# A two-tap gated convolution recast as three half-width products over two batches, in a decoder layer on one core

## The edit

The two-tap convolution is rewritten for pairs of output columns. With W0 and W1 the taps, three products are formed on half the columns: m0 = W0 (x[2i-1] - x[2i]), m1 = (W0 + W1) x[2i], m2 = W1 (x[2i+1] - x[2i]); the even output is m0 + m1 and the odd one m1 + m2. The half columns of two batches stand side by side, so a matmul still has 512 columns, and `finish` takes two passes of two batches instead of four of one. In a group each product runs through its four channel blocks before the next begins, the middle one, m1, first and with a signal of its own; VectorE adds m1 to both outputs when it comes and then m0 and m2, each time over 1024 elements. The three weight sets and their parts (1.5 MB a group) are made once by GpSimd during the attention, one group per four of its head slots, stored to DRAM, and loaded ready-made by each pass. The inputs' differences and parts are made at the end of each output projection. The feed-forward tiles run one per group, from the sixth group on, in the same pass, with the last ones in the next projection or at the end.

```diff
+        def load_taps(sp, w):
+            sp.dma_start(taps[:], conv_w[bass.ds(w, 1), :, :, :].rearrange("a p (t c) n -> p (a t) (c n)", t=2))\
+                .then_inc(taps_in, DMA)
...
+                                     wide[:].rearrange("p v a n -> p (v a n)").bitcast(F32)).then_inc(wide_out, DMA)
+                        if not last:
+                            load_taps(sp, it + 1)
 
                 for k in range(4):
                     slot(0, k, first=True)
@@ -361,9 +383,9 @@
                     slot(LAST, k, last=True)
...
+                def tap_parts(w):
+
+                    pool.wait_ge(taps_in, w * DMA + DMA)
+                    pool.wait_ge(wide_out, w * DMA + DMA)
+                    pool.sem_inc(waited, 1)
+                    hi, lo = wide[:, 0:3:2, 0, :], wide[:, 0:3:2, 1, :]
+                    nc.gpsimd.tensor_copy(hi, taps[:]).then_inc(taps_hi, 1)
+                    pool.wait_ge(taps_hi, w + 1)
+                    nc.gpsimd.tensor_tensor(lo, taps[:], hi.bitcast(F32), ALU.subtract).then_inc(taps_lo, 1)
+
+                def both_parts(w):
+
+                    hi, lo = wide[:, 1, 0, :], wide[:, 1, 1, :]
+                    nc.gpsimd.tensor_tensor(both[:], taps[:, 0, :], taps[:, 1, :], ALU.add).then_inc(both_made, 1)
+                    pool.wait_ge(both_made, w + 1)
+                    pool.sem_inc(waited, 1)
+                    nc.gpsimd.tensor_copy(hi, both[:]).then_inc(both_hi, 1)
+                    pool.wait_ge(both_hi, w + 1)
+                    pool.wait_ge(taps_lo, w + 1)
+                    nc.gpsimd.tensor_tensor(lo, both[:], hi.bitcast(F32), ALU.subtract).then_inc(wide_made, 1)
+
...
-                def load_w(w):
-                    sp.dma_start(raw[w % 2][:], conv_w[w % CONVS]).then_inc(raw_in[w % 2], DMA)
...
+                def load_w(n):
+                    sp.dma_start(cw[n % 2][:].rearrange("p v a c n -> p (v a c n)").bitcast(F32), cw_scr[n % CONVS])\
+                        .then_inc(cw_in[n % 2], DMA)
...
+                        m, g = s // 4, s % 4
+                        if p * CONVS + s + 2 < 2 * CONVS and s + 2 < CONVS:
+
+                            sp.wait_ge(conv_full, p * CONVS + s + 1)
+                            load_w(p * CONVS + s + 2)
+                        if p == 0 and s == 1:
...
-                def lo_w(w, i):
-
-                    pool.wait_ge(w_hi, w + 1)
-                    G.tensor_tensor(cwl[i % 4][:], raw[i % 2][:], cwh[i % 4][:].bitcast(F32), ALU.subtract).then_inc(w_lo, 1)
...
+                def last_term(p, c):
+
+                    for pos in (8 + c, 12 + c):
...
+                        pool.wait_ge(tanh_made, KC)
+                    G.tensor_tensor(tmp[c][:, 1, :].rearrange("p (b i) -> p b i", b=2), x1[:, :, c, 2:F + 1:2],
+                                    x1[:, :, c, 1:F + 1:2], ALU.subtract).then_inc(wx_last, 1)
...
+                def high_parts(p, c):
+
+                    if p == 1:
+                        act.wait_ge(conv_full, CONVS)
+                    act.wait_ge(normed, place["wo", p, 12 + c] + 1 + RING)
+                    act.wait_ge(pad_made, p + 1)
+                    A.copy(wx[1][0][:, c, :, :], x1[:, :, c, 1:F + 1:2]).then_inc(wx_hi, 1)
+                    for v, made in ((0, wx_first), (2, wx_last)):
+                        act.wait_ge(made, p * KC + c + 1)
+                        A.copy(wx[v][0][:, c, :, :], tmp[c][:, v // 2, :].rearrange("p (b i) -> p b i", b=2)).then_inc(wx_hi, 1)
...
-                def turn(b, first=False, last=False):
-                    for m in range(KC):
...
-                                ffn_tile(b - 1, 2 * m + j, ffn_row(b - 1))
-                        for g in range(4):
...
-                                    turned(b - 1, 2 * m + 2 + j)
...
+                def convs(p):
+                    for s in range(CONVS):
+                        n = p * CONVS + s
+                        ffn_part(p, s)
+                        if s < 2:
+                            pe.wait_ge(wo_out, p * TILES + TILES - 1 + s)
+                        else:
+                            pe.wait_ge(gate_in, n - 1)
+                        pe.wait_ge(cw_in[n % 2], (n // 2 + 1) * DMA)
+                        into = (mem["pair"][s % 2][:, 0:HALF], bank[4 + s % 2], mem["pair"][s % 2][:, HALF:2 * HALF])
+                        for v in (1, 0, 2):
                             for c in range(KC):
-                                if w == 0:
-                                    pe.wait_ge(x1_lo, b * KC + c + 1)
-                                mm = product3(nc, bank[2 + g], [
-                                    (cwh[w % 4][:, tap * KC + c, :], cwl[w % 4][:, tap * KC + c, :],
-                                     x1h[:, c, tap:tap + F], x1l[:, c, tap:tap + F])
-                                    for tap in range(2)], c == 0, c == KC - 1)
-                            mm.then_inc(conv_full, 1)
-                    if not last:
-                        wo_stage(b + 1, wo_row(b + 1), True)
...
+                def ffn_part(p, s):
+                    if 0 <= s - 3 < TILES:
+                        rounded(p, s - 3)
+                    if s >= 5:
+                        out_of_ffn(p, s - 5)
+
+                def first_term(p, c):
+
+                    for pos in (8 + c, 12 + c):
...
+                    V.tensor_tensor(tmp[c][:, 0, :].rearrange("p (b i) -> p b i", b=2), x1[:, :, c, 0:F:2],
+                                    x1[:, :, c, 1:F + 1:2], ALU.subtract).then_inc(wx_first, 1)
+
+                def low_parts(p, c):
+                    n = p * KC + c
+                    dve.wait_ge(wx_hi, 3 * n + 1)
+                    V.tensor_tensor(wx[1][1][:, c, :, :], x1[:, :, c, 1:F + 1:2], wx[1][0][:, c, :, :].bitcast(F32), ALU.subtract)
+                    dve.wait_ge(wx_first, n + 1)
+                    for i, v in enumerate((0, 2)):
+                        dve.wait_ge(wx_hi, 3 * n + 2 + i)
+                        low = V.tensor_tensor(wx[v][1][:, c, :, :], tmp[c][:, v // 2, :].rearrange("p (b i) -> p b i", b=2),
+                                              wx[v][0][:, c, :, :].bitcast(F32), ALU.subtract)
+                    low.then_inc(wx_made, 1)
...
-                            dve.wait_ge(c_in[g], cells * DMA + DMA)
-                            V.tensor_tensor(gin[g][:], bank[2 + g], gin[g][:], ALU.add).then_inc(gate_in, 1)
...
+                def convs(p):
+                    for s in range(CONVS):
+                        m, g = s // 4, s % 4
+                        both = gin[:, g, :, :].rearrange("p b (i e) -> p b i e", e=2)
+                        dve.wait_ge(conv_mid, p * CONVS + s + 1)
+                        dve.wait_ge(c_in[g], (p * KC + m + 1) * DMA)
+                        steps.done(V.tensor_tensor(
+                            both, bank[4 + s % 2].rearrange("p (b i a) -> p b i a", b=2, a=1).broadcast_to([P, 2, HF, 2]),
+                            both, ALU.add))
+                        dve.wait_ge(conv_full, p * CONVS + s + 1)
+                        V.tensor_tensor(both, mem["pair"][s % 2][:].rearrange("p (e b i) -> p b i e", e=2, b=2), both,
+                                        ALU.add).then_inc(gate_in, 1)
+                        if g == 2:
```

More of the change, by code:

```diff
@@ L652, in done, with finish, wo_tile, ffn_tile @@
         self.engine.wait_ge(self.sem, self.base + self.n)
-def finish(nc, mem, us_scr, r_scr, on_scr, norm, late, x_nat, ctx_in, wo_b, conv_w, conv_b, z0, tern_t, ffn_b, act_scale, out):
+def finish(nc, mem, us_scr, r_scr, on_scr, cw_scr, norm, late, x_nat, ctx_in, wo_b, conv_b, z0, tern_t, ffn_b, act_scale, out):
     TT = S // P
+    HF = F // 2
     GATES = (0, 2, 3, 1)
     CONVS = 4 * KC
-    CHUNKS = 2 * KC
+    TILES = 2 * TT
     RING = 4
-    DC = 2 * HEADS * HALF // P
-    LAST = B - 1
+    WO_BANKS = (0, 1, 4, 2, 3, 5)
+    ORDER = (tuple(range(TILES)), (0, 1, 2, 4, 5, 6, 3, 8, 9, 7, 10, 11, 12, 13, 14, 15))
+    FFN_AFTER = ({}, {1: 16, 3: 17, 5: 18, 7: 19, 8: 20})
+    FFN_SLOT = ({}, {0: 16, 2: 17, 5: 18, 7: 19, 9: 20, 10: 21})
+    X_AT = {2: 9, 6: 12, 7: 10, 9: 13, 10: 11, 11: 14, 14: 15}
+    def wo_tile(pos):
+        return pos // 4 % 2, pos % 4 + (KC if pos < 8 else 0)
+    def ffn_tile(q):
+        return q % 2, q // 4 + (KC if q % 4 < 2 else 0)
+    def ffn_of(bi, t):
+        return 4 * (t % KC) + (0 if t >= KC else 2) + bi
+    place = {}
+    def takes(*key):
+        place[key] = len(place)
+    for p in range(2):
+        for i, pos in enumerate(ORDER[p]):
+            takes("wo", p, pos)
+            if i in FFN_AFTER[p]:
+                takes("ffn", p - 1, FFN_AFTER[p][i] - 5)
+        for s in range(CONVS + (5 if p else 0)):
+            if s < CONVS and s % 4 >= 2:
+                for bi in range(2):
+                    takes("ch"[s % 4 - 2], p, s // 4, bi)
+            if s >= 5:
+                takes("ffn", p, s - 5)
+    added = {(0, pos): pos for pos in range(TILES)}
```

(244 more changed lines are left out.)

543 lines of the change are left out of this document (207 added, 336 removed).

## The computation

```python
# x (4, 1024, 512); ctx (4, 2048, 512); z0 (4, 1024, 1)
# 1. attention: q, k, v each through two linear maps; 32 heads of 16; softmax; output map
x = layernorm(x + attention(x) @ wo.T + wo_b)
# 2. gated two-tap convolution; the rows of x are its channels, the first 512 enter it
z1h, z1c = x[:, :512], x[:, 512:]                  # channels are rows of x
xp   = concat([z0[:, :512], z1h], axis=2)          # pad one column ahead
conv = conv1d(xp, weight)                          # weight (2048, 512, 2): W0*x[i-1] + W1*x[i]
it, ot, gt, ft = split(ctx + conv + bias, 4, axis=1)
ct = sigmoid(ft) * concat([z0[:, 512:], z1c], 2)[:, :, :-1] + sigmoid(it) * tanh(gt)
ht = sigmoid(ot) * tanh(ct)
x = layernorm(x + concat([ht, ct], axis=1))
# 3. ternary product
x_int = clip(round(x / act_scale), -127, 127)
x = layernorm(x + (x_int * act_scale) @ (ternary - 1).T + ffn_b)
```

## Where the time went without the edit

| What | Value |
|---|---|
| Median of three runs | 2329.92 us |
| The profiled execution's own time | 2322.11 us |
| Span of the profiled execution | 2320.4 us |
| Mean granted clock of TensorE, share of full speed | 0.97 |
| Busy: TensorE, VectorE, ScalarE, GpSimd | 2196.6, 1666.1, 1378.5, 527.1 us |
| First matmul of the output projection | 1735.08 us from the span's start |
| VectorE's maxima in the attention (1024 elements each) | 1024 times 1219 ns, idle before them 140.8 us, almost all ended by TensorE |

### Its profile

How to read it: one execution, slowest core, us unless ns; L and a number is a source line. 1 busy time by engine, 2 the same in 40 slices (tenths; PEclk the granted TensorE clock), 3 DMA queues, 4 the chain that set the end, 5 groups by cost and what they waited for, 6 DMA issues and landing times. The chain is left out here.

```text
span 2320.4 us, 41687 instructions
## 1 busy us (share of the span) xinstructions
PE 2196.6 (95%) x11688; PEld 1261.3 (54%) x11688; DVE 1666.1 (72%) x1709; ACT 1378.5 (59%) x2501; POOL 527.1 (23%) x942
## 2 busy tenths in 40 slices
PE   8999987999999999999999999999987989889895
PEld 4788873444444444444444444444436867667673
DVE  3333337888999999999999999999934456756564
ACT  0112112877888888888888888888873434444343
POOL 0000000011111111111111111111116566755654
PEclk9999995999999999999999999999998999999997
DMA  4355536434444454444544544445445534435331
GB/s 150 107 165 154 153 115 77 82 91 97 97 95 102 86 101 97 94 98 91 104 95 92 98 98 91 103 87 101 84 150 171 197 121 168 163 131 181 100 132 46
DMA packets 207248, 264.91 MB, mean 114 GB/s; under 512 B 106448, under 2 KB 106448, under 8 KB 201040
## 3 DMA queue, kind: packets, MB, share of 16 engines
q1 hardware_dynamic: 207184, 264.14, 45.8%
HBM read 185.90 MB, written 76.02 MB: 113 GB/s over the span
## 5 line engine op out<-in xcount | busy, mean ns | idle before, releaser
L488 DVE TENSOR_REDUCE neg_max<-psum 128x1 f32<-128x1024 f32 x1024 | 1204.8, 1219 | 140.8 <-PE psum L376 140.7
L468 ACT ACTIVATE probs<-psum 128x512 f32<-128x512 f32 x2048 | 1065.9, 605 | 312.0 <-PE psum L394 311.5
L394 PE MATMUL psum<-q_op,k_op 50*128 50x512 f32 x2048 | 757.6, 451 | 7.3 <-ACT probs L468 5.2
L394 PEld LDWEIGHTS psum<-q_op,k_op 50*128 50x128 f32 x2048 | 355.0, 192 | 584.6 <-ACT probs L468 574.6
L376 PE MATMUL psum<-k_op,q_op 48*128 48x512 f32 x2048 | 630.8, 488 | 21.8 <-DMA k_op<-qk_parts_dram 14.3
L403 PE MATMUL psum<-probs,v_op 128*32 128x512 f32 x4096 | 547.3, 606 | 1.6
L376 PEld LDWEIGHTS psum<-k_op,q_op 48*128 48x128 f32 x2048 | 388.9, 315 | 51.1 <-DVE neg_max L488 19.1
L535 POOL CAST neg_max_parts<-neg_max 128x8 fp32r<-128x8 f32 x128 | 24.2, 189 | 911.6 <-DVE neg_max L488 911.6
L149 PE MATMUL psum<-x_hi,conv_w_hi 128*128 128x512 f32 x512 | 211.3, 413 | 11.6 <-DVE x_lo L1165 11.6
L149 PE MATMUL psum<-x_lo,conv_w_hi 128*128 128x512 f32 x512 | 205.8, 402 | 0.0
L149 PE MATMUL psum<-x_hi,conv_w_lo 128*128 128x512 f32 x512 | 205.6, 402 | 0.0
(11 more groups left out here) (93 smaller groups left out, 1916.6 us busy)
## 6 DMA issues: line engine op xcount, KB each, us to landing
q_op<-qk_parts_dram SPq DMA_DIRECT2D x384, 128.0 KB, 3.7
qk_parts_dram<-qk_parts SPq DMA_DIRECT2D x128, 256.0 KB, 3.1
conv_w_raw<-in_conv_w_dram SPq DMA_DIRECT2D x64, 512.0 KB, 3.3
k_op<-qk_parts_dram SPq DMA_DIRECT2D x384, 64.0 KB, 3.6
attended_dram<-out SPq DMA_DIRECT2D x64, 256.0 KB, 2.1
attended_parts_dram<-o_parts SPq DMA_DIRECT2D x128, 128.0 KB, 2.1
gate_in<-in_ctx_dram SPq DMA_DIRECT2D x64, 256.0 KB, 3.5
x_block<-in_x_t_dram SPq DMA_DIRECT2D x8, 1024.0 KB, 6.4
```

The lines of the kernel that those rows point to most:

```text
L394: nc.tensor.matmul(s2_bank[cell % RING], kop[i][r, j // 2, n // 2 * P:(n // 2 + 1) * P], qop[i][r, j // 2, j % 2 * HALF:(j % 2 + 1) * HALF ...
L468: nc.scalar.activation(probs[n % DEEP][:, j, :], s2_bank[cell % RING], ACT.Exp, scale=SCALE).then_inc(exp_done, 1)
L488: nc.vector.tensor_reduce(mx[b][:, t:t + 1], s1_bank[t % 2][:], AX_X, ALU.max, negate=True).then_inc(maxed, 1)
```

## Timing with the edit

Run time went down by 3.5%.

The changed kernel took 2247.9 us, the median of four runs (2243.46 to 2249.76), against 2328.43 us before: a ratio of 0.9653, 95% interval 0.9631 to 0.9675, 80.5 us faster. The forecast was 2225 us with a range of 2180 to 2280.

A forecast was written before the change was run, and what follows sets the result against it. TensorE was taken to set the pace, with VectorE stalling it in every third group of four. Sum: 1735 + 44 + 11 + 162 + 60 + 11 + 162 + 30 = 2215 us span, plus about 10: 2225 us, range 2180 to 2280.

The forecast's parts named there:

- The worth of the matmuls: Last stage: TensorE sets the pace at 0.227 us a matmul, so 384 fewer convolution matmuls are worth 87 us.
- hand-overs: Last stage: of the last 585 us matmuls fill 465; the other 120 us were counted as hand-overs.
- The weight work that leaves the stage: Last stage: GpSimd loses 64 subtractions of 2.4 us, ScalarE 64 casts of 1.04 us; neither was TensorE's limit.
- The weight work under the attention: Attention: GpSimd gets an estimated 7 us per four heads, at no cost, since VectorE's reductions fill that stage.
- VectorE's share: Convolution groups: evictions 1.25 us each, 80 us instead of 44; VectorE needs 14 us in every third of four, stalling TensorE.
- the 162 us of the sum: Each convolution pass: 16 groups, five of them without a feed-forward tile, take 162 us.
- The sum: Whole profiled span: 1735 us before the change acts plus the later stage's terms gives 2215 us.
- the first projection: First output projection, at the last stage's start: 44 us, as 16 x 2.7.
- the second projection: Second output projection, between the convolution passes: 60 us, including the feed-forward tails.
- the end: After the second convolution pass: the last tiles take 30 us.
- The two input transforms: After each output projection: building the convolution's inputs adds 11 us each time.
- The way to slower: Convolution groups: 1.5 MB weight transfers and VectorE's bursts stretch them to 15 us, about 2345 us; chance of slower 0.03.

## Review

### Why the prediction was right in size and wrong in its account

The main cause of the 80 us is two things that give most of it only together: a quarter fewer convolution matmuls (1152 instead of 1536), and the splitting of the convolution's weights taken out of the last stage. In the kernel before, cutting the matmuls alone to the new count (three of four channel blocks) brought 23 us, making the weight work alone light (rounding and splitting only an eighth of each weight tile) 30 us, and both 91 us. The changed kernel has both and brought 80.5. With its matmuls alone put back to 1536 it lost 51 us of last stage; its weight splits were not put back, so their share is read from the kernel before.

| Last stage (from the first output-projection matmul to the end), us | 1536 convolution matmuls | 1152 convolution matmuls |
|---|---|---|
| Kernel before, weights split in the stage | 585.3 | 547.2 |
| Kernel before, weight work light | 552.4 | 481.0 |
| Changed kernel | 550.6 | 499.6 |

- **The worth of the matmuls.** The prediction took 384 fewer matmuls to be worth 87 us, because TensorE sets the pace. The spacing of 0.227 us was right, and TensorE's busy time fell by 85.3 us. But that this time would come off the end by itself was wrong. With the matmuls put back the changed kernel's stage grew by 51 us; with the matmuls cut in the kernel before it fell by 38 us, and TensorE's idle time rose from 77 to 121 us. The 120 us called hand-overs were misread too: TensorE was idle for 77 us of them, and the rest holds 128 transposes and matmuls at a lower granted clock (0.93 on average).
- **The weight work that leaves the stage.** The prediction said that ScalarE's and GpSimd's splits were not TensorE's limit. This is the step that failed: it named the in-order queues that the splits share with the norms and gave them no price. The splits cost 33 us at the old matmul count and 66 us (547.2 - 481.0) at the new one. Of these 66 us, 51 are TensorE's idle time and 15 its busy time, at a granted clock of 0.89 with the splits and 0.93 without most of them. With the matmuls cut and the splits left in, TensorE waited 75.6 us for ScalarE's copies of the turned integer tiles (45.8 with light splits), 11.8 us for transfers of the projection's inputs (none) and 9.0 us for GpSimd's low weight parts (none). Which part of the price is queue order and which is VectorE's operations stretched by GpSimd (last section) was not separated.
- **The weight work under the attention.** It was expected to cost nothing there, at 7 us of GpSimd per four heads. It took 6.6 us, and the cost held as far as it can be read: VectorE's 1024 maxima took 1219 ns each before and after, idle before them 140.8 and 141.4 us, and the last key-by-query matmul came at 1700.5 us, where it came at 1699.1 to 1705.7 us in four kernels without that work.
- **VectorE's share.** The prediction let VectorE's bursts stretch a group from 9.5 to 11 us. Evictions took 1.22 us against 1.25 estimated. A pass of 16 groups took 167.4 us, 10.5 a group, and 12.2 with 48 matmuls, where TensorE hardly waits. That this is close to the 162 us of the sum is partly luck. VectorE worked 6.8 us a group, not 9. The burst of gate products behind the third group of four does hold TensorE up, but by no more than 1.9 us a time: at 1935.79 us a feed-forward matmul starts, 1.91 us late, behind a run of VectorE that began with those products at 1927.32. Of the 13 and 15 us that TensorE was idle in the two passes, about 4 each were waits for the last input parts at the start, and 4.4 each for ScalarE's rounded copy of the first feed-forward tile. One more VectorE operation of 1.2 us in every group of the changed kernel, 39 us in all, left its ratio at 0.9657 beside 0.9653, so it is not VectorE's total.
- **The sum.** It gave a span of 2215 us, against 2247.9. The differences: the stage's late start +13; the first projection 50 instead of 44, its first 7.7 us at a granted clock of 0.78; the two convolution passes 167.4 instead of 162 each, +11; the second projection with the wait behind the groups 64 instead of 60; the end 35 instead of 30. The two input transforms were 9.7 and 5.8 us of waiting instead of 11 each, -7, with the rest of their wait inside the passes. Together +33. That the number fell into the range is in part luck: it rests on the splits leaving together with the matmuls, to which the prediction gave no price. The matmuls alone brought the kernel before 23 us, which would make about 2305 us and lie outside the range.
- **The late start** is not the change's: a fall of the granted clock to 0.50 in the last head of the attention, seen too in kernels whose attention was untouched, which began the stage at 1746 to 1751 us.
- **The way to slower.** Transfers and VectorE's bursts were to stretch groups to 15 us. This did not happen: 1.5 MB landed in 6.9 us (median) inside a group of 10.5 us, and VectorE waited once, 1.9 us, for context. The price given for it, 2345 us, does not follow either: 32 groups at 15 us are 480 us instead of 324, which would make about 2380 us.
- **What the rest of the rewrite costs.** The kernel before with both edits is 0.5% quicker than the changed one (0.9605 and 0.9653, intervals that overlap a little). In the profiles the convolution passes make the difference: 335 us in the changed kernel, 313 us (75.8 + 79.3 + 79.3 + 78.7) in the kernel before with both. That kernel does not compute the convolution and still splits an eighth of each weight tile, so this is no better kernel, only a measure of what the rewrite adds to the two savings.

TensorE's busy share was 87% of the stage before and 85% after, and did not show any of this. The Trainium skill, "Trainium Kernel Development and Optimization", section Performance Expectations, calls matmul busy time a bad measure of closeness to the limit, because matmuls are pipelined; the trace agrees: a matmul is recorded with 0.39 us and the next starts 0.227 us later.

### What to carry to other kernels

When TensorE is busy 87% of a stage, price a cut of its work together with whatever else the stage has to do per group: if the waits for other engines stay, part of the cut comes back as idle time. Here, with the weight splits left in place, TensorE's busy time fell by 82 us and its idle time rose by 44. Equal idle time before and after doesn't prove that nothing but the matmuls changed. Here it was 77 us in both, but the waits for ScalarE's turned tiles fell from 46.0 to 7.2 us, while those for VectorE's feed-forward tiles rose from 2.2 to 24.2 and those for the convolution's input parts from 11.6 to 23.7. Work that is the same for every pass, like splitting weights, is worth moving under a stage with a different limit. Its price is read by making it small in the old kernel, and with the other saving in place as well as without it: here 66 us against 33.

### What the runs showed of the hardware

GpSimd's weight subtraction held VectorE up directly. The product of two gate tiles in SBUF, 512 elements, in the kernel before and then with light weight work (only an eighth of each weight tile rounded and split) (groups of VectorE's instructions; count, busy us, mean ns, idle before):

```profile
L1226 DVE TENSOR_TENSOR gate<-gate 128x512 f32<-128x512 f32 x16 | 22.6, 1414 | 12.7 <-ACT gate L1023 12.7
```

```profile
L1226 DVE TENSOR_TENSOR gate<-gate 128x512 f32<-128x512 f32 x16 | 11.1, 692 | 12.6 <-ACT gate L1023 12.6
```

The same instruction took 1414 ns on average beside GpSimd's 2.4 us subtractions and 692 ns without most of them; with the subtractions left in and a quarter of the convolution matmuls left out its median was 2344 ns. The single instructions show how. In the kernel before, the five of the 16 that ran beside no GpSimd instruction took 0.69 us, and the eight that began during a weight subtraction took 1.86 to 2.28 us, each ending about 0.55 us after that subtraction did. Operations with one input from SBUF were held up as well: VectorE's scalings and roundings of the feed-forward tiles took 0.43 to 0.48 us beside no GpSimd instruction, but 2.30 to 2.66 us where they began during a weight subtraction. An addition with one input from PSUM took 691 and 692 ns, and VectorE's maxima from PSUM stayed at 1219 ns when GpSimd got more to do under the attention. Over the stage VectorE's busy time fell from 330.7 to 279.9 us with no operation removed from it. The Trainium skill, "GPSIMD Engine Reference", section 1, Specifications, says that GpSimd's interfaces to SBUF are shared with VectorE and contend with VectorE instructions that run in a two-port mode or have two SBUF inputs; the rows of the product, which has two SBUF inputs, agree: 1414 ns against 692.
